# Layer 0 of a four-layer graph kernel: the order of the adjacency fetches on one queue

**Profile.** How to read it: one execution, slowest core, us unless ns; L and a number is a source line. 1 busy time by engine, 2 the same in 40 slices (tenths; PEclk the granted TensorE clock), 3 DMA queues, 4 the chain that set the end, 5 groups by cost and what they waited for, 6 DMA issues and landing times.

```text
span 505.2 us, 9440 instructions
## 1 busy us (share of the span) xinstructions
PE 479.3 (95%) x3254; PEld 443.7 (88%) x3254; DVE 344.4 (68%) x667; ACT 246.1 (49%) x369; POOL 133.2 (26%) x278
## 2 busy tenths in 40 slices
PE   2888999999999999999999999999999999999992
PEld 1788999999888999999979888999988999998891
DVE  2668988799898888898445566545566554566643
ACT  3567776768555665665434342333333333333230
POOL 1211211035155466556310111101111110111112
PEclk9999999999999999999999999999999999999997
DMA  8999999980336244334202220222222022222000
GB/s 284 367 391 387 381 387 394 417 339 1 108 143 249 94 158 166 114 138 166 84 0 84 86 95 16 79 94 93 93 93 71 29 87 93 93 93 95 12 10 25
DMA packets 27313, 77.20 MB, mean 153 GB/s; under 512 B 1936, under 2 KB 18576, under 8 KB 20368
## 3 DMA queue, kind: packets, MB, share of 16 engines
q1 hardware_dynamic: 26432, 75.12, 41.0%
q10 hardware_dynamic: 848, 1.64, 0.9%
HBM read 74.66 MB, written 2.10 MB: 152 GB/s over the span
## 4 chain that ended last, share of the span: by engine, by line
PE 87%; DMA 6%; DVE 2%; SPq 1%; issue 1%; ACT 1%; POOL 1%; POOLq 0%; DVEq 0%
PE psum L1344 13%; PE psum L1505 6%; PE psum L1506 6%; PE psum L1507 6%; PE psum L1404 6%; PE psum L1405 6%; PE psum L1406 6%; PE psum L1493 6%; DMA column_pairs<-adjT_dram 5%; PE psum L1279 3%; PE psum L1283 3%; PE psum L1281 3%; PE psum L1528 3%; PE psum L1342 2%; PE psum L1340 2%; PE psum L1341 2%
## 5 line engine op out<-in xcount | busy, mean ns | idle before, releaser
L801 ACT ACTIVATE part_hi<-psum 128x512 fp32r<-128x512 f32 x64 | 36.7, 597 | 87.1 <-PE psum L1493 86.6
L1505 PE MATMUL psum<-opA_hi,part_hi 128*128 128x256 f32 x256 | 75.6, 295 | 0.3 <-DVE ysum L1096 0.3
L1344 PE MATMUL psum<-X,incidences 128*128 128x256 f32 x320 | 74.7, 379 | 0.1
L1506 PE MATMUL psum<-opA_lo,part_hi 128*128 128x256 f32 x256 | 72.3, 283 | 0.0
L1507 PE MATMUL psum<-opA_hi,part_lo 128*128 128x256 f32 x256 | 72.3, 283 | 0.0
L1344 PEld LDWEIGHTS psum<-X,incidences 128*128 128x128 f32 x320 | 58.2, 190 | 7.0 <-ACT X L685 0.5
L1279 PE MATMUL psum<-opA_hi,keyT_hi 128*128 128x256 f32 x192 | 57.1, 298 | 4.3 <-DVE opA_lo L881 4.3
L1404 PE MATMUL psum<-keyT_hi,q_hi 128*128 128x512 f32 x128 | 54.4, 425 | 0.0
L1283 PE MATMUL psum<-opA_hi,keyT_lo 128*128 128x256 f32 x192 | 54.4, 283 | 0.0
L1281 PE MATMUL psum<-opA_lo,keyT_hi 128*128 128x256 f32 x192 | 54.3, 283 | 0.0
L1405 PE MATMUL psum<-keyT_lo,q_hi 128*128 128x512 f32 x128 | 50.4, 394 | 0.0
(11 more groups left out here) (192 smaller groups left out, 1190.5 us busy)
## 6 DMA issues: line engine op xcount, KB each, us to landing
raw<-adjT_dram SPq DMA_DIRECT2D x16, 1024.0 KB, 4.8
raw<-adj_dram SPq DMA_DIRECT2D x16, 1024.0 KB, 4.9
column_pairs<-adjT_dram SPq DMA_DIRECT2D x7, 1536.0 KB, 12.4
X<-adj_dram SPq DMA_DIRECT2D x8, 1024.0 KB, 12.2
incidences<-adj_dram SPq DMA_DIRECT2D x8, 1024.0 KB, 12.9
X<-adjT_dram SPq DMA_DIRECT2D x2, 1024.0 KB, 10.8
X<-x_dram SPq DMA_DIRECT2D x2, 1024.0 KB, 10.8
incidences<-adjT_dram SPq DMA_DIRECT2D x2, 1024.0 KB, 8.6
```

Of the source, the lines that this page charges most:

```text
L1344: last = nc.tensor.matmul(acc_weighted[s], inc[s][:, j * P:(j + 1) * P], X[:, j, :], start=j == 0, stop=j == TILES - 1)
L1505: nc.tensor.matmul(attended, hi, opA_hi[:, j, :], start=j == 0, stop=False)
L1506: nc.tensor.matmul(attended, hi, opA_lo[:, j, :], start=False, stop=False)
```

**Starting point.**

| what | value |
|---|---|
| median of three runs | 507.78 us (507.24 to 508.72) |
| the profiled execution's own time | 506.98 us |
| its span in the profile | 505.2 us |
| TensorE busy | 479.3 us, 95% of the span |
| VectorE busy | 344.4 us, 68% |
| ScalarE busy | 246.1 us, 49% |
| VectorE idle for the split of the columns (`keyT_lo`), 15 times | 17.2 us |

**Task.**

```python
def _L0_gnn_ref(x, adj_matrix, weight):
    n = adj_matrix.shape[0]
    deg = jnp.sum(adj_matrix, axis=1)
    dinv = (deg + 1.0) ** (-0.5)
    aug = dinv[:, None] * (adj_matrix + jnp.eye(n, dtype=adj_matrix.dtype)) * dinv[None, :]
    return jax.nn.relu(aug @ x @ weight)
...
x = _layernorm(x + _L0_gnn_ref(x, adj, L0_gnn_weight), axis=-1)
x = _layernorm(x + _L1_gnn_ref(x, adj), axis=-1)
x = _layernorm(x + _L2_gnn_ref(x, adj, adj, ...), axis=-1)
x = _layernorm(x + _L3_gnn_ref(x, adj, ...), axis=-1)
```

**Modification.** The column pair is requested before the even rows of its step; the even rows follow it at once. The odd rows are held back until `col_lo` reads 2p, which is the end of the low part of step 2p - 2, three steps before they are summed (before, they waited only for their slot and the queue). The second, third and fourth parts of the transposed rows are placed otherwise: after pair 1 but ahead of rows 3, after pair 3, and after pair 5.

```diff
             transposed_rows(1)
+            rows(2)
             for p in range(1, TILES // 2):
-                rows(2 * p)
                 column_pair(p)
+                if p > 1:
+                    rows(2 * p)
+                if p in (1, 3, 5):
+                    transposed_rows({1: 2, 3: 3, 5: 4}[p])
+                sp.wait_ge(col_lo, 2 * p)
                 rows(2 * p + 1)
-                if p in (1, 2, 4):
-                    transposed_rows({1: 2, 2: 3, 4: 4}[p])
             rest(0)
```

**Predicted.** TensorE was taken as full from 51.2 us in layer 0, leaving about 4.1 us of earlier gaps; step 4's unchanged, step 6's closed, tenths won at step 2 and perhaps lost at step 3 gave -0.7, to 507.1 us (505.2 to 509.3).

**After the run.** Change in run time: +0.36%.

Twenty runs of each kernel gave 509.77 us for the changed one (507.33 to 512.65) and 507.75 us for the one before (505.50 to 509.32): a ratio of 1.0036, with a 95% interval of 1.0020 to 1.0052. The change makes the kernel about 2 us slower. The profiled execution of the changed kernel took 510.70 us with a span of 508.8 us, 3.6 us longer than the span before. Both profiles lie on the outer side of their medians (506.98 against 507.75 us before, 510.70 against 509.77 after), so the two profiles differ by more than the kernels do.

A forecast was written before the change was run, and what follows sets the result against it.

The forecast's parts named there:

- the price of rows 4 behind pair 2: Ahead of step 4: the later rows 4 leave the copy's start and the 1.57 us gap about as they were.
- my 34 to 35: Estimated landing of rows 4 in us, after which their sum takes 1.91 us on ScalarE.
- My -0.7 us: Forecast sum of all effects on the gaps before 51.2 us, from 507.8 to 507.1 us.
- some tenths ahead of step 2: Gap of 2.09 us ahead of step 2: held odd rows leave less sharing the queue with pair 1, gaining some tenths.
- The way to the other side that I named: Rows 3 and 4 land 1 to 1.5 us too late, giving 509.5 us; slower was given a chance of 0.16.
- I had 2.6 and 3.8: Earlier landing in us of pairs 2 and 3, from 1 and 1.5 MB less ahead of them at 390 GB/s.
- The slack of the later steps: Later steps have slack as TensorE stays full at 385 GB/s; the last odd rows' later request is hidden.

The follow-up runs named there:

- the one with only the pairs exchanged: The kernel before with only each column pair and its even rows exchanged, from pair 2 on; 510.06 us against 508.29, ratio 1.0037.

**Why the prediction was wrong.**

I forecast 507.1 us, a gain of 0.7 us, with a range up to 509.3 and a chance of 0.16 for slower. The changed kernel took 509.77 us against 507.75: 0.36% slower, and outside the range.

**The main cause.** Rows 4 are now requested behind column pair 2 and land at 35.17 us in place of 30.05. Their sum comes first on ScalarE, so step 4 starts later, after TensorE has idled 2.07 us in place of 1.57. With rows 4 alone put back ahead of pair 2, the kernel took 507.80 us against 508.29 (ratio 1.0000, interval 0.9979 to 1.0021). With that one exchange made in the kernel before, it took 509.10 against 508.25 (ratio 1.0026, 1.0008 to 1.0043), and with all later even rows put back in the changed one, 510.05 against 507.60 (1.0048, 1.0027 to 1.0068). The held odd rows, the moved transposed rows and the later pairs are not needed for a loss, and without the exchange at pair 2 they make none that can be measured; whether they add to it is not settled, as these intervals overlap.

**The step that failed.** I put the price of rows 4 behind pair 2 at nothing: the copy of pair 2's columns would start "at 36 to 37, about where it started", and so "the gap of step 4 stays about as it is". Rows 4 landed at 35.17, just behind my 34 to 35, the copy started at 37.08, and the gap grew by 0.5 us in that profile and by 0.9 to 1.4 us in three other kernels with rows 4 behind pair 2. In place of nothing the exchange alone cost a ratio of 1.0026, some 1.3 us. I also counted a gap as nothing but the time by which the next step starts late, and had no term for the clock.

**The gain that was not there.** My -0.7 us was the gap ahead of step 6, closed by the earlier pair 3, and some tenths ahead of step 2. Ahead of step 2 nothing was won: the gap was 2.17 us in place of 2.09. The gap ahead of step 6 did close, but by luck as to the reason: it is also gone when pair 3 keeps its old place and only rows 4 come late, because step 4 then starts late, and with rows 4 put back and pair 3 early it shrank only to 0.28 us. Even that brought nothing (ratio 1.0000): rows 8, behind their pair, landed at 55.90 and step 8 waited 0.41 us for them.

**The way to the other side that I named.** It was rows 3 and 4 landing too late, step 4 near 42 us and all shifted by 1.7 us, to 509.5. For rows 4 that is the right place, and its size is close to what was measured, though my own range ended below it. Step 4 started at 40.89, the closed gap ahead of step 6 gave some 0.7 us back, and rows 3 cost no wait ahead of step 3. So the end of this path was met, but not by a plain shift.

**What a late start and a gap cost.** About the first 0.7 us of a late step 4 is free, because TensorE then no longer waits ahead of step 6 (0.47 us of gap, some 0.7 from start to start). With six added products in the kernel before, step 4 started at 41.04 us in place of 40.15 and the time was 507.94 us against 508.29, ratio 0.9997 (0.9980 to 1.0013). What goes beyond that stays: with the later even rows put back, step 4 started at 41.76 and layer 0 ended 0.92 us late in the profile, with a whole clock. The other cost is the clock. In the profile of the changed kernel it was at half from 40 to 46 us in the windows behind the gap, by estimate 1.5 of the 1.57 us by which layer 0 ended late. But a gap of that length need not bring it: behind gaps of 2.48, 2.71 and 2.93 us in three other kernels the clock was whole, and in three kernels it fell behind the gap of 2.1 us ahead of step 2, which every kernel here has. With nothing but a wait added for TensorE ahead of step 4, and every fetch as before, the time was 510.09 against 507.60, ratio 1.0034 (1.0012 to 1.0056). There the clock accounts for the loss: its mean over the runs was 0.9864 against 0.9896, by estimate 1.6 of the 1.7 us. A stretch of three to four microseconds at 1.2 GHz cost about 1.5 us where no later wait took it up. The Trainium skill, "TensorE: Matmul & The Clock Gate", Part 1, says that the slow clock is the default and activity releases it, that this gate has only two levels, and that the number of slow products of one kernel varies from run to run. On the levels the traces agree: the low windows go down to 0.50 and no lower. On activity they don't bear it out throughout, since the clock also fell between 122 and 130 us with TensorE shown as busy all the time.

**Where I was right.** Both pairs landed earlier, pair 2 by 3.6 us and pair 3 by 4.7 (I had 2.6 and 3.8). The slack of the later steps was real for the held rows and the last odd rows. It was thinner than I said for the even rows behind their pairs: in three profiles of kernels with that order step 12 waited 0.31, 0.62 and 1.29 us, in the profile of the changed kernel itself not at all.

**What stays open.** Filling the gap of the changed kernel with products did not bring its time back: 509.80 us against 508.29, ratio 1.0028 (1.0011 to 1.0045), with a whole clock up to 498 us in the profile and 2.56 us of lateness, which goes with late rows 4 and rows 12. Filling it in the kernel with the one exchange gave 1.0013 (0.9994 to 1.0032), which fits half of the loss or none, and there the products outlasted the gap. That one exchange did not lower the mean clock (0.9886 against 0.9887) and still cost 1.0026; its profile shows only 0.21 us of it in layer 0. So rows 4 behind pair 2 are shown to cause the loss, but how its 2 us divide between late steps, the clock and the end of the span is not settled. In the kernel with the added wait the profile has only 0.75 us of gap there, and layer 0 on time, because the clock had fallen earlier; its loss comes from the stretch at 122 to 128 us. That the wait causes that fall 80 us later was only seen together, not isolated. An order of ScalarE and VectorE that splits the columns before they sum the rows gave 509.23 against 508.25 (1.0021, 0.9999 to 1.0043), and says nothing on it, because it brought a wait of its own.

**What to carry to other kernels.**

When one queue feeds two operands of a step, look at which of them has the longer chain of work behind it: fewer bytes ahead of the one gain nothing if the other, with a sum of 1.91 us in front of it, lands behind. Look at a wait of TensorE twice, once as a late start, of which a later wait may give a part back (0.7 us here), and once as idle time, after which the clock was at half in some profiles and whole in others. Judge such a change by the times of many runs beside the kernel before on the same chip, and neither by one profile nor by the mean clock, since a single execution of the kernel before differs from another on one chip by up to 4.6 us (505.78 to 510.41). And test the gain by itself: here the order without its costly exchange won nothing.

**What the runs showed of the hardware that was not expected.**

The granted clock fell to half in stretches where TensorE shows as busy all the time: 2.00 of 2.00 us in every window from 122 to 128 us in the kernel with the added wait, and from 124 to 130 in the one with only the pairs exchanged. Shortly before, from 120 to 124 us in the first of them, TensorE runs products of only one or two columns; whether they matter is not shown, as the same products run in the kernel before with a whole clock in its profile. A fall of the clock thus need not stand behind the gap that one suspects.

The last ten microseconds of the span vary although every kernel does the same work there. The last four products, in the kernel before and in the changed one:

```profile
497.40 1.30 PE L1528 MATMUL psum<-wvo_sb,xT_tile 128*128 128x256 f32 x4 [0.47 <-ACT xT_tile L816]
```

```profile
499.08 2.07 PE L1531 MATMUL psum<-wvo_sb,xT_tile 128*128 128x256 f32 x4 [0.47 <-ACT xT_tile L819]
```

They stand behind a gap of 2.94 us, two transposes and a further 0.47 us of waiting, and take 1.30 to 2.07 us over eleven profiles, depending on when the clock falls to half. From the end of the last store's issue to the end of the span another 3.2 to 4.7 us pass, with the same 128 KB. In the two profiled executions of before and after these make 2.0 of the 3.6 us between the spans, although the changed order adds no work there. From the end of the gap of 2.94 us to the end of the span it is 10.1 to 10.8 us in four profiles (changed, rows 4 behind pair 2 alone, later rows put back, wait added) and 8.6 to 9.2 in the other seven, that of the kernel before among them. With one profile of each kernel it stays open whether that is chance or a part of the loss.
